# Three mixes of a layer in one run of matmuls, and new orders of work around them

## The chip, the cores and the metric

The kernel runs on one core of a Trainium2 chip. Its engines work beside each other, each on its own list of instructions in program order: TensorE (PE in the profile), VectorE (DVE), ScalarE (ACT), GpSimd (POOL) and SyncE (SP), which issues the DMAs. They meet at semaphores only. The metric is the device time of one launch in microseconds (us), as the median over runs.

## What is computed

Sixteen sequences of 112 tokens with 512 channels pass through two layers. The first is a cross attention over 375 context rows. The second is a recurrent block; what the change touches lies in it:

```python
xa = _ln(x, ln1_w, ln1_b)
sx = concatenate([state[:, 1:2] - xa[:, :1], xa[:, :-1] - xa[:, 1:]], axis=1)
xxx = tanh((xa + sx * maa_x) @ maa_w1).reshape(b, l, 5, 32)
xxx = einsum('blfd,fde->blfe', xxx, maa_w2)
xm = xa[:, :, None] + sx[:, :, None] * (maa_stack + xxx)
xk, xw, xv, xr, xg = (xm[:, :, j] for j in range(5))
w = exp(-exp(time_decay + tanh(xw @ td_w1) @ td_w2))
r, k, v, g = xr @ Wr.T, xk @ Wk.T, xv @ Wv.T, silu(xg @ Wg.T)
# out[t] = r[t] (u k[t] v[t] + s),  s = k[t] v[t] + w[t] s, per head
# group norm of out, times g, @ Wo.T, plus x; then a feed-forward part
```

The five mixes are the five slices of `xm`. Each is a small product of 32 rows (`maa_w2[f]`), an addition and a multiplication by `sx`, and an addition of `xa`.

## The kernel before

The first phase (`cross_attention`) runs over the 16 sequences; the second (`rwkv_block`) follows it on the same engines, in 17 steps n = 1 to 17. A step of the second phase works on up to four sequences at once: it makes the mixes and projections of sequence n (`pre`), the recurrence of m = n - 1 (`scans`), the group norm, output projection and feed-forward part of l = n - 2 (`post`), and the first layer norm of p = n + 1 (`more`). Step 0, the first sequence's mixes and projections, lies in the last step of the attention (`last_step` on DVE, PE and the others). Steps 3 to 15 do all of this (15 has no `more`) and are called regular here; steps 1 and 2 lack the earlier sequences. The work is cut into eight chunks' worth of tokens (`CH` = 8), so that the recurrence becomes scans over chunk sums.

Nothing plans the order at run time: each engine has a function `step` (POOL L1167, DVE L1470, ACT L1745, PE L2046) that lists its pieces by hand, and semaphores hold a piece until what it reads is there and what it overwrites has been read.

The pieces that the text follows:
- `maa_first` (L1828) and `tanh_maa` (L1560): the mixes' first product and its tanh, `th`. The rows of `th` that belong to a mix are set by `MIX_ROW`: row block r lies in partitions 32 (r mod 4) of half r // 4.
- `maa_second` (L1857): the mixes' second product for those mixes that it is called with, in turns of 128 output channels, each as two column halves of 64. Mix f goes to PSUM bank `MIX_BANK[f]` of three, after the waits in `mix_bank_free` (L1840).
- `mix` on DVE (L1261) adds the constant and multiplies by `sx`; `mix` on POOL adds `xa` and gives `xm`, of which two buffers exist.
- `decay_first` (L1870), `tanh_td` (L1569), `decay_second` (L1878), `decay_rate`, `decay_factor`: the decay w. `decay_first`, `decay_second` and mix 3 use the same bank, number 1 of the three.
- `decay_key` on DVE (L1280) multiplies the keys by powers of w; `chunk_keys_decayed` (ACT, L1634) puts them into `ktil`, which PE transposes (`transpose_keys`, L1926). `prefixes` (L1320) are running products of w, `near_products` and `near_values` the part of the recurrence inside a chunk, `attend_near` their sums over heads on PE, `chunk_sums` (L1940) the sums over chunks, `copy_sums` their way to `st`, `scan` (L1335) the recurrence over chunks, `product` (POOL and DVE) and `reduce` its output.
- `gn_mean`, `centre`, `square`, `gn_var`, `gn_rstd`, `group_norm`, `gn_affine`, `gate_output`, `project_out`: the group norm, in this order of dependence, to the output projection. `gate` (L1273) makes the gate g.
- `copy_vtok` and `spread_value`: the values by token, and 13 DMAs on SP's queue that lay them out by blocks for `chunk_sums`.

## Time and profile before

| | us |
|---|---|
| median of 3 runs | 1421.01 (1417.73 to 1424.62) |
| profiled execution | 1417.84 |
| its span | 1416.0 |
| PE busy | 1345.9 (95%) |
| DVE busy | 937.3 (66%) |
| ACT busy | 735.0 (52%) |
| POOL busy | 492.0 (35%) |

Times in the profile count from the start of the span. The second phase begins near 640 us. A busy share says nothing of who is waited for: the rows below name, behind an instruction, how long its engine was idle before it and what ended that ("<- issue" where no other engine did). A run of like instructions is one row, with the number of its records; PE shows two records for each of these matmuls in float32, and the rows of a run end a little after the next run's start, since ends overlap. The granted clock of PE is 1.00 at 2.4 GHz and 0.50 at 1.2 GHz. Bank numbers are left out of the rows' names.

### The profile page before, as it was taken

What the parts mean: (1) busy time and instruction counts of PE and PEld (TensorE: products, weight loads), DVE (VectorE), ACT (ScalarE), POOL (GpSimd) and SP (SyncE); (2) the same over time, 40 slices, a digit from 0 to 9 for tenths busy, and PEclk for the clock granted to TensorE, in tenths of its full rate; (3) what the DMA queues carried; (4) which work ended last, traced back from release to release, by engine and by line L of the source; (5) the groups of instructions that cost most, each with busy time, mean ns of one, the idle gap of its engine ahead of it and who ended that gap; (6) DMA issues with size and microseconds to landing.
All of it is one profiled execution on the core that took longest, in us unless ns stands there. A gap on an engine that the chain in (4) does not pass through costs nothing.

```text
span 1416.0 us, 42770 instructions
## 1 busy us (share of the span) xinstructions
PE 1345.9 (95%) x17120; PEld 953.0 (67%) x17120; DVE 937.3 (66%) x2431; ACT 735.0 (52%) x1772; POOL 492.0 (35%) x550
## 2 busy tenths in 40 slices
PE   4899999999999999988899999999999999999977
PEld 4777777777777777666666666766676667666634
DVE  3455555555555555447778887888788778887863
ACT  4666666766677766533334443444344434443332
POOL 2322222222222211114455444643464346434540
PEclk9999999999999999989899999999999999999979
DMA  5423222222222222213000110001100110010000
GB/s 168 140 86 107 99 69 70 73 75 75 75 75 74 75 68 73 80 48 129 22 20 9 28 28 21 10 26 27 27 5 24 27 27 5 25 28 21 6 22 14
DMA packets 47145, 73.70 MB, mean 52 GB/s; under 512 B 21413, under 2 KB 24101, under 8 KB 45445
## 3 DMA queue, kind: packets, MB, share of 16 engines
q1 hardware_dynamic: 46981, 71.24, 16.5%
q8 instruction: 136, 2.23, 0.7%
q14 instruction: 28, 0.23, 0.0%
HBM read 60.24 MB, written 7.57 MB: 48 GB/s over the span
## 4 chain that ended last, share of the span: by engine, by line
PE 49%; DVE 1%; issue 1%; ACT 0%; POOL 0%; DVEq 0%; ACTq 0%
PE b_bank L1811 16%; PE b_bank L1817 12%; PE b_bank L1922 4%; PE b_bank L1959 3%; PE b_bank L1865 3%; PE b_bank L1948 2%; PE b_bank L1975 1%; PE b_bank L1908 1%; PE b_bank L1882 1%; PE b_bank L1804 1%; PE b_bank L1875 1%; PE b_bank L1835 1%; PE b_bank L1837 1%; PE b_bank L1984 1%; PE b_bank L1966 1%
## 5 line engine op out<-in xcount | busy, mean ns | idle before, releaser
L1119 POOL TENSOR_TENSOR rst<-rp,st 128x448 f32<-128x448 f32 x192 | 194.0, 1030 | 75.4 <-DVE st L1339 49.9
L441 DVE CUSTOM_DVE_ANT_0 probs<-score_banks,unmask 112x375 f32<-112x375 f32 x256 | 124.8, 544 | 93.0 <-issue 93.0
L1111 POOL TENSOR_TENSOR xm<-mixed,xa 128x448 f32<-128x448 f32 x80 | 87.8, 1099 | 253.9 <-DVE mixed L1268 253.4
L587 ACT ACTIVATE probs<-probs,least_inv 112x375 f32<-112x375 f32 x256 | 152.4, 605 | 32.5 <-DVE least_inv L441 32.5
L458 DVE SCALAR_TENSOR_TENSOR probsT<-score_banks,least_cols 125x448 f32<-125x448 f32 x192 | 107.9, 618 | 54.2 <-PE score_banks L754 52.0
L602 ACT ACTIVATE probsT<-probsT,key_mask 125x448 f32<-125x448 f32 x192 | 114.6, 661 | 48.0 <-DVE probsT L458 47.8
L335 POOL TENSOR_TENSOR aT_lo<-whole,aT_hi 128x375 fp32r<-128x375 f32 x64 | 58.9, 921 | 194.7 <-ACT whole L568 192.6
L1268 DVE SCALAR_TENSOR_TENSOR mixed<-b_bank,vec_sb,sx 128x112 f32<-128x112 f32 x320 | 82.8, 326 | 47.6 <-PE b_bank L1865 46.1
L695 PE MATMUL ring_bank<-aT_hi,wk_lo 128*128 128x376 f32 x256 | 91.2, 356 | 2.5 <-issue 2.5
L369 POOL TENSOR_TENSOR ctx_rstd<-ctx_var_eps,a_eps_exp 125x3 f32<-125x3 f32 x16 | 13.8, 864 | 214.5 <-DVE ctx_var_eps L414 214.5
L696 PE MATMUL ring_bank<-aT_lo,wk_hi 128*128 128x376 f32 x256 | 85.5, 334 | 0.0
L697 PE MATMUL ring_bank<-aT_hi,wk_hi 128*128 128x376 f32 x256 | 85.5, 334 | 0.0
L695 PE MATMUL ring_bank<-wv_hi,aT_lo 128*126 128x512 f32 x192 | 79.3, 413 | 0.4 <-DVE wv_lo L428 0.4
L1347 DVE TENSOR_TENSOR rst<-rp,st 128x448 f32<-128x448 f32 x64 | 75.7, 1182 | 4.2 <-PE b_bank L1922 4.2
L696 PE MATMUL ring_bank<-wv_lo,aT_hi 128*126 128x512 f32 x192 | 75.9, 395 | 0.0
L697 PE MATMUL ring_bank<-wv_hi,aT_hi 128*126 128x512 f32 x192 | 75.8, 395 | 0.0
L1318 DVE TENSOR_TENSOR bv<-bv,ktil 128x392 f32<-128x392 f32 (+6 forms) x112 | 70.1, 626 | 3.8
L1550 ACT ACTIVATE xa<-b_bank,vec_sb 128x112 f32<-128x112 f32 x64 | 23.2, 442 | 86.6 <-POOL xm L1111 81.0
L754 PEld LDWEIGHTS score_banks<-query,keyT 32*125 32x125 f32 x1536 | 47.8, 183 | 30.2 <-issue 19.5
L754 PE MATMUL score_banks<-query,keyT 32*125 32x112 f32 x1536 | 59.2, 283 | 9.0 <-DVE least_inv L441 6.9
L781 PE MATMUL av_bank<-wo_sb,attnT 128*112 128x512 f32 x128 | 60.6, 617 | 4.5 <-DVE attnT L465 3.8
L1922 PE MATMUL b_bank<-rst,b_collect 128*32 128x448 f32 x512 | 58.8, 554 | 3.5 <-POOL rst L1119 3.5
(183 smaller groups left out, 3087.4 us busy)
## 6 DMA issues: line engine op xcount, KB each, us to landing
least_cols<-values_of_two_batches SPq DMA_DIRECT2D x32, 437.5 KB
ctx_tok<-in_ctx SPq DMA_DIRECT2D x16, 750.0 KB
xT_sb<-in_xT SPq DMA_DIRECT2D x16, 224.0 KB, 2.7
inv_cols<-values_of_two_batches SPq DMA_DIRECT2D x128, 28.0 KB, 3.6
x_tok<-in_x SPq DMA_DIRECT2D x16, 224.0 KB, 2.6
x_between_layers<-x_tok SPq DMA_DIRECT2D x16, 224.0 KB, 4.4
b_x<-x_between_layers SPq DMA_DIRECT2D x16, 224.0 KB, 2.9
x_post<-x_between_layers SPq DMA_DIRECT2D x16, 224.0 KB, 2.8
```

Source lines behind the costliest of these rows:

```text
L441: dve.tensor_tensor_reduce(out=probs[:, g % 2, i], in0=score_bank[0:T, i, 0:TC], in1=unmask[:, m[1]], scale=-SCALE, scalar=-LOWEST, op0=AL ...
L458: dve.scalar_tensor_tensor(out=probsT[:, g % 2, k].rearrange("p (i t) -> p i t", t=T), in0=score_bank[0:TK, :, k * T:(k + 1) * T], scalar= ...
L587: act.activation(probs[:, g % 2, i], probs[:, g % 2, i], ACT.Exp, scale=-1.0, bias=least_at(m, g, i), accum_out=sums[:, g, i:i + 1]).then_ ...
L602: act.activation(probsT[:, g % 2, k], probsT[:, g % 2, k], ACT.Exp, bias=key_mask[:, m[1], k:k + 1]).then_inc(s_expT, 1)
L695: pe.matmul(dst, ll, rh, start=start, stop=False)
L696: pe.matmul(dst, lh, rl, start=False, stop=False)
L697: return pe.matmul(dst, lh, rh, start=False, stop=stop)
L754: last = pe.matmul(score_bank[0:TK, i, k * T:(k + 1) * T], keyT[rows, m[1], g, k * TK:(k + 1) * TK], query[rows, m[1], g], start=True, sto ...
L1119: pool.tensor_tensor(by_chunk(rst[:, j % NPROD]), by_chunk(rp[:].rearrange("p c t -> p (c t)")), state_of(j), ALU.mult).then_inc(s_pprod, 1)
L1811: last = pe.matmul(dst[half, o * T:(o + 1) * T], w[:, c, o * P:(o + 1) * P][:, half], src[:, c], start=(c == 0), stop=(c == C - 1))
L1817: last = pe.matmul(dst[0:T, :], src[:, c], w[:, c], start=(c == 0), stop=(c == C - 1))
L1922: last = pe.matmul(out_bank[q * (P // QUAD):(q + 1) * (P // QUAD), 0:CT], collect[:, j], rst[:, j % NPROD], start=(r == 0), stop=(r == QUA ...
```

## The change

Nothing is computed otherwise. The fifth mix's rows move from row block 4 to 5 (partitions 32 to 63 instead of 0 to 31 of the second half), so the third, fourth and fifth mix lie in three different 32-row strips, and `maa_second` is called with all three at once. That needs bank 1 earlier, so mix 3 waits for the decay's tanh (`s_ttd`) instead of the decay's exponent (`s_etd`); `decay_second`, which writes the bank again, waits for the fourth mix on DVE, and the projection of r for the exponent. The step lists of PE, DVE, ACT and POOL are written anew, with a case `early` for steps 1 and 2 in which DVE's decay powers and gate come first. The last step of the attention has the same run of three.

```diff
+MAA_ORDER = ["maa_k", "maa_w", "maa_v", "maa_r", "maa_g"]
+LAST_ROWS = slice(MD, 2 * MD)
-MIX_ROW = [1, 2, 0, 3, 4]
+MIX_ROW = [1, 2, 0, 3, 5]
@@ PE, mix_bank_free, decay_second, project
             elif f == 3:
-                pe.wait_ge(s_etd, count(b, 1, 1))
+                pe.wait_ge(s_ttd, count(b, 1, 1))
         def decay_second(b):
+            pe.wait_ge(s_mixed, count(b, MAA, 4))
             pe.wait_ge(s_ttd, count(b, 1, 1))
-            if f < 4:
+            if f == 3:
+                pe.wait_ge(s_etd, count(b, 1, 1))
+            elif f < 4:
@@ PE, last step of the attention
-            second.maa_second((0, 0), (2,))
             second.decay_first((0, 0))
...
             weigh_values(m, 3)
+            second.maa_second((0, 0), (2, 3, 4))
+            project_out(m)
             second.decay_second((0, 0))
-            project_out(m)
             second.project((0, 0), 2, "wk", second.k_done)
-            second.maa_second((0, 0), (3, 4))
@@ PE, step (the new list, without its conditions on scans and post)
+            early = is_batch(n, 1) or is_batch(n, 2)
             maa_second(n, (0, 1))
+            transpose_keys(m)
+            if early:
+                decay_first(n)
             bonus(m); chunk_sums_free(m)
             gn_mean(l)
             chunk_sums(m)
+            if early:
+                project(n, 1, "wv", s_vmm)
             gn_var(l)
             attend_near(m, 0)
+            if not early:
+                project(n, 1, "wv", s_vmm)
             attend_near(m, 1); attend_near(m, 2)
+            if not early:
+                decay_first(n)
+            maa_second(n, (2, 3, 4))
             attend_near(m, 3)
             project_out(l)
+            decay_second(n)
             project(n, 2, "wk", s_kmm); reduce(m, 0); transpose_post(l); transpose_value(n); reduce(m, 1)
             project(n, 4, "wg", s_gmm); transpose_x(p); project(n, 3, "wr", s_rmm); reduce(m, 2)
             maa_first(p); reduce(m, 3); ffn_key(l); ffn_receptance(l); ffn_value(l)
@@ POOL, step
+            if more and not early:
+                rstd1(p)
             rec_key(m)
...
@@ DVE, step
-                prefixes(m)
                 for d in range(2, CH + 1):
                     decay_key(m, d)
+            if early:
+                gate(m)
+            near_products(m, 0)
+            if early:
+                mix(n, 0)
+                mix(n, 1)
+            near_products(m, 1); prefixes(m); near_products(m, 2)
...
```

**ACT in a regular step**, from the copy of the chunk sums (`st`) to the copy of the value projection and the scaling of the group norm (the four `sq` by `half_gn`); `ttd` is the tanh of the decay, `etd` the decay's exponent. Before:

```order
L1670 COPY st<-b_bank 128x64x8
L1670 COPY st<-b_bank 128x64x5
L1573 ACTIVATE ttd<-b_bank 64x112
...
L1685 ACTIVATE sq<-cen 128x448
L1582 ACTIVATE etd<-b_bank,vec_sb 128x112 x4
L1691 ACT_TABLE_LOAD
L1691 ACTIVATE sq<-b_bank,b_eps 128x448
L1693 ACT_TABLE_LOAD
L1693 ACTIVATE sq<-sq 128x448
L1550 ACTIVATE sq<-cen,half_gn 128x112 x4
```

After:

```order
L1682 COPY st<-b_bank 128x64x8
L1682 COPY st<-b_bank 128x64x5
L1703 ACT_TABLE_LOAD
L1703 ACTIVATE sq<-b_bank,b_eps 128x448
L1705 ACT_TABLE_LOAD
L1705 ACTIVATE sq<-sq 128x448
...
L1614 COPY v_sb<-b_bank 128x448
L1562 ACTIVATE sq<-cen,half_gn 128x112 x4
L1585 ACTIVATE ttd<-b_bank 64x112
```

The tanh of the decay stood ahead of the group norm's root; now it stands behind the whole group norm.

**PE in a regular step**, from the end of the chunk sums to the output projection (`b_wo`). `th` is the second product of mixes, `b_td` the decay's two products, `b_headmean` the group norm's mean (of `wkv`) and variance (of `sq`), `rg` the near groups. Before:

```order
L1865 MATMUL b_bank<-th,b_maa 64x112 x8
L1875 MATMUL b_bank<-xm,b_td 64x112 x4
L1975 MATMUL b_bank<-wkv,b_headmean 128x448
L1882 MATMUL b_bank<-ttd,b_td 64x112 x8
L1959 MATMUL b_bank<-rg,b_same_head 128x448 x2
L1984 MATMUL b_bank<-sq,b_headmean 128x448
L1811 MATMUL b_bank<-xm,b_wv 64x112 x32
L1959 MATMUL b_bank<-rg,b_same_head 128x448
L1811 MATMUL b_bank<-xm,b_wk 64x112 x32
L1922 MATMUL b_bank<-rst,b_collect 32x448 x4
L1865 MATMUL b_bank<-th,b_maa 64x112 x16
```

After:

```order
L2000 MATMUL b_bank<-sq,b_headmean 128x448
L1975 MATMUL b_bank<-rg,b_same_head 128x448
L1824 MATMUL b_bank<-xm,b_wv 64x112 x32
L1975 MATMUL b_bank<-rg,b_same_head 128x448 x2
L1888 MATMUL b_bank<-xm,b_td 64x112 x4
L1878 MATMUL b_bank<-th,b_maa 64x112 x24
L1975 MATMUL b_bank<-rg,b_same_head 128x224
L1830 MATMUL b_bank<-b_wo,rk 112x512 x4
L1896 MATMUL b_bank<-ttd,b_td 64x112 x8
L1824 MATMUL b_bank<-xm,b_wk 64x112 x32
```

Two runs of the mixes' second product (8 and 16 matmuls) became one of 24, directly behind the decay's first product; the mean went ahead of the chunk sums, and the decay's second product behind the output projection.

**DVE at the start of step 1**, behind the attention's last mix input (`xin`). `gk` is the keys times powers of the decay, `prefix` the running products, `rg` the near products. Before:

```order
L1257 SCALAR_TENSOR_TENSOR xin<-sx,vec_sb,xa 128x112 x4
L1277 SCALAR_TENSOR_TENSOR gate<-etd,b_bank 128x448
L1324 SCALAR_TENSOR_TENSOR prefix<-wz,chunk_first 128x540
L1290 TENSOR_TENSOR gk<-key,wz 128x392
L1290 TENSOR_TENSOR gk<-gk,wz 128x56x6
```

After:

```order
L1260 SCALAR_TENSOR_TENSOR xin<-sx,vec_sb,xa 128x112 x4
L1293 TENSOR_TENSOR gk<-key,wz 128x392
L1293 TENSOR_TENSOR gk<-gk,wz 128x56x6
...
L1280 SCALAR_TENSOR_TENSOR gate<-etd,b_bank 128x448
L1304 TENSOR_TENSOR rg<-rec,key 128x392
L1304 TENSOR_TENSOR rg<-rec,gk 128x56
L1271 SCALAR_TENSOR_TENSOR mixed<-b_bank,vec_sb,sx 128x112 x8
```

The powers moved ahead of the gate and the prefixes, and the first two mixes directly behind the first near products.

## Rows read from the trace of the kernel before

**Rows 1.** Who waited for whom, PE, 720 to 1300 us: total, times, longest.

```profile
PE b_bank L1948 <- issue: 1.8, 3, 0.8
PE b_bank L1865 <- issue: 0.9, 1, 0.9
```

**Rows 2.** Order of time, PE, one regular step: start, length, line, records, idle before.

```profile
836.70 0.60 PE L1931 MATMUL b_bank<-ident_sb,ktil 128*112 128x128 f32 x4
837.23 0.99 PE L1865 MATMUL b_bank<-th,b_maa 32*64 32x112 f32 x32
...
839.07 2.01 PE L1948 MATMUL b_bank<-vbd,kz 64*32 64x128 f32 x128
841.01 0.98 PE L1865 MATMUL b_bank<-th,b_maa 32*64 32x112 f32 x16
841.93 0.98 PE L1875 MATMUL b_bank<-xm,b_td 128*64 128x112 f32 x8
842.84 1.02 PE L1975 MATMUL b_bank<-wkv,b_headmean 128*128 128x448 f32 x2
...
844.71 1.77 PE L1959 MATMUL b_bank<-rg,b_same_head 128*128 128x448 f32 x4
846.31 0.91 PE L1984 MATMUL b_bank<-sq,b_headmean 128*128 128x448 f32 x2
847.16 3.29 PE L1811 MATMUL b_bank<-xm,b_wv 128*64 128x112 f32 x64
...
882.99 0.60 PE L1931 MATMUL b_bank<-ident_sb,ktil 128*112 128x128 f32 x4
```

**Rows 3.** Order of time, PE: the first groups of steps 3 and 15.

```profile
743.02 0.60 PE L1931 MATMUL b_bank<-ident_sb,ktil 128*112 128x128 f32 x4
...
1304.07 0.60 PE L1931 MATMUL b_bank<-ident_sb,ktil 128*112 128x128 f32 x4
```

**Rows 4.** Who waited for whom, PE, 640 to 1416 us.

```profile
PE b_bank L1931 <- ACT ktil L1641: 9.6, 2, 4.9
```

**Rows 5.** Order of time, PE: the next x's transposition, and the first keys.

```profile
638.66 0.57 PE L1804 MATMUL b_bank<-ident_sb,ln_tok 112*128 112x112 f32 x4 [1.63 <-DVE mixed L1268]
...
652.04 1.07 PE L1931 MATMUL b_bank<-ident_sb,ktil 128*112 128x128 f32 x4 [4.87 <-ACT ktil L1641]
```

**Rows 6.** Order of time, ACT, the step of rows 2.

```profile
841.15 0.99 ACT L1670 COPY st<-b_bank 128x512 f32<-128x512 f32 x2 [0.98 <-PE b_bank L1948]
842.95 0.26 ACT L1573 ACTIVATE ttd<-b_bank 64x112 f32<-64x112 f32 x1 [0.80 <-PE b_bank L1875]
...
852.30 1.60 ACT L1550 ACTIVATE sq<-cen,half_gn 128x112 f32<-128x112 f32 x4 [2.37 <-DVE cen L1378]
```

**Rows 7.** Order of time, DVE, the step of rows 2.

```profile
844.43 2.02 DVE L1339 TENSOR_TENSOR_SCAN st<-drep,st 128x896 f32<-128x896 f32 x1
...
848.89 2.85 DVE L1347 TENSOR_TENSOR rst<-rp,st 128x448 f32<-128x448 f32 x1
851.65 0.61 DVE L1378 TENSOR_TENSOR cen<-cen,sq 128x448 f32<-128x448 f32 x1
```

**Rows 8.** Order of time, PE: two of the gaps that end with "issue".

```profile
748.17 0.33 PE L1948 MATMUL b_bank<-vbd,kz 64*32 64x128 f32 x3 [0.80 <-issue]
...
1120.82 0.98 PE L1865 MATMUL b_bank<-th,b_maa 32*64 32x112 f32 x15 [0.94 <-issue]
```

**Rows 9.** Order of time, DVE and POOL, step 1.

```profile
667.60 4.05 DVE L1318 TENSOR_TENSOR bv<-bv,ktil 128x336 f32<-128x336 f32 x1
...
667.53 3.76 POOL L1119 TENSOR_TENSOR rst<-rp,st 128x448 f32<-128x448 f32 x4
```

**Rows 10.** The costliest groups: shapes, count, busy us, mean ns, idle before.

```profile
L1318 DVE TENSOR_TENSOR bv<-bv,ktil 128x392 f32<-128x392 f32 (+6 forms) x112 | 70.1, 626 | 3.8
```

**Rows 11.** Stretches, PE: length, busy us (records), granted clock, DMA share, GB/s.

```profile
748.00:751.00 3.00, 2.83 (x29) 1.00 0.04 8
...
1123.00:1126.00 3.00, 3.00 (x19) 0.50 0.00 0
```

More of the change, by code:

```diff
@@ L496, in last_step @@
             second.mix_input((0, 1))
-            second.gate((0, 0))
         def step(n, project, attend, normalise, finish):
@@ L1181, in step @@
                 product(m, 1)
-            if more:
-                rstd1(p)
+            if post:
+                gate_output(l, scan)
             if scan:
@@ L1186, in step @@
                 product(m, 4)
-            if post:
-                gate_output(l, scan)
+            if pre:
+                mix(n, 2)
             if scan:
                 product(m, 5)
-                product(m, 6)
-                product(m, 8)
             if pre:
                 mix(n, 3)
+            if post:
+                rstd2(l)
             if scan:
-                product(m, 9)
+                product(m, 6)
             if pre:
@@ L1199, in step @@
             if scan:
+                product(m, 8)
+                product(m, 9)
                 product(m, 10)
-            if more:
-                xa_state(p)
-            if post:
-                rstd2(l)
-            if scan:
                 product(m, 12)
@@ L1208, in step @@
                 product(m, 14)
+            if more:
+                xa_state(p)
         def rest():
@@ L1491, in step @@
                 finish(later(n, -3))
-            if pre:
+            if pre and not early:
                 mix(n, 0)
             if scans:
-                bonus_value(m)
-            if more:
-                stats1(p)
-            if pre:
-                mix(n, 1)
-                mix(n, 2)
+                near_products(m, 3)
             if post:
@@ L1503, in step @@
             if scans:
+                bonus_value(m)
+            if pre and not early:
+                mix(n, 1)
+            if scans:
                 scan(m)
                 near_values(m, 0)
-                product(m, 3)
             if post:
@@ L1521, in step @@
             if scans:
+                product(m, 3)
                 product(m, 7)
-            if more:
-                token_shift(p)
+            if pre:
+                mix(n, 4)
             if post:
@@ L1531, in step @@
                 shift2(l)
+            if scans:
+                product(m, 11)
+            if more:
+                token_shift(p)
+                mix_input(p)
             if scans:
@@ L1536, in step @@
                 ffn_input(l, xr2, "ffn_r", s_xr2)
-            if more:
-                mix_input(p)
-            if pre:
+            if pre and not is_batch(n, 1):
                 gate(n)
@@ L2102, in step @@
                 ffn_receptance(l)
-            if more:
-                maa_first(p)
-            if post:
                 ffn_value(l)
```

124 lines of the change are left out of this document (64 added, 60 removed).

## Prediction, made before the changed kernel was run

> **What bounds the kernel now.** I read the busy shares by stretch first, then who waits for whom, then the order of time of one step. In the second phase TensorE (PE) hardly stops. From 720 to 1300 us it waits for no other engine: the list of its waits holds only "issue", 2.7 us in four gaps [rows 1]. A regular step therefore lasts as long as PE's own groups of matmuls: from one transposition of the keys to the next, 836.70 to 882.99, 46.29 us [rows 2]. Twelve steps, from 743.02 to 1304.07, take 561.05 us [rows 3]; twelve times 46.29 is 555.48, so the gaps, with what follows them, hold 5.6 us. PE does wait at the start of the phase: 9.6 us in two waits for the chunk keys and 1.63 us for a mix [rows 4, 5]. So an edit counts if it shortens PE's list, if it puts a new wait into it, or if it shortens the start. I make the sum against the profiled execution's own 1417.84 us (span 1416.00), which lies 3.17 us below the median of the three runs, 1421.01.
>
> **The merged run: what it takes from PE.** The mixes' second product runs three times in a step now: the first two mixes together, the third alone, the last two together. The run of one mix begins at 841.01 and the next group at 841.93: 0.92 us. The run of two begins at 837.23 and, by the same distance, also fills about 0.9 us (0.99 against 0.98 with its end) for twice the matmuls [rows 2]. The mixes sit in different 32-row strips and different banks, so a second strip costs nothing that one sees. With the new rows (0, 96 and 32) the last three also sit in three strips, and I take 0.92 us for the run of three. One run less: 0.92 us off each of 13 regular steps (3 to 15).
>
> No row shows three strips of 32 by 64 at once. The nearest rows, one and two strips, give 0.92; three serial strips would give another 0.92 and take the whole gain back. The Trainium skill ("TensorE: Matmul & The Clock Gate", Part 3: Packing small matmuls) has 3.07 times the speed for four row strips, not four; as an estimate by that page, four strips take 1.3 times one, at most 0.28 us more a run, 3.6 us over 13 steps, and the sum below would be 3.9 us instead of 7.5. The two-strip row here shows no such loss, and I stay with it.
>
> **The wait that the run of three brings.** It writes bank 1, which still holds the decay's first product, so it waits until ScalarE (ACT) has taken the tanh of it. Before, the group-norm mean stood between that product and its reader; now the decay's first product is the group straight ahead. On ACT, the tanh now stands behind the scaling of the group norm.
> - At least: the first product starts at 841.93, the tanh starts at 842.95 and takes 0.26 [rows 2, 6]. It is ready 1.28 us after the product's start; the product's group fills 0.91. Wait 0.37.
> - By the chain: I count from the step's start. The key transposition, the run of two and the bonus take 2.37 as before (836.70 to 839.07), then the mean 0.95 (1.87 to 844.71 less 0.92 for the decay's second product), the chunk sums 1.94, the variance 0.85, one near group 0.80, the value projection 3.22 (3.29 with its end), two near groups 1.60, the first product 0.91: PE reaches the run at 12.64 [rows 2]. The chunk sums begin at 3.32. ACT's copy of them ends 3.07 after their start (839.07 to 842.14), 6.39 [rows 2, 6]. VectorE's (DVE) scan and first near values take 4.46 (844.43 to 848.89), 10.85; the group norm 0.61, 11.46 [rows 7]; the scaling 1.60, the tanh 0.26: 13.36 [rows 6]. Wait 0.72.
>
> I take 0.6, nearer the chain, since ACT overlaps the ends of its instructions a little. A regular step becomes 46.29 - 0.92 + 0.6, some 0.32 us shorter; over 13 steps 4.2 us (2.6 to 7.2 by the two waits). Behind the waiting run on PE are the last near group and the output projection. The projection needs the gated output, which starts when the scaling ends, 13.1, and it stands two groups behind the run: no second wait as I count. The decay's second product now also waits for the fourth mix, but the output projection covers that in steps 2 to 15.
>
> **What moves beside it.** Value transposition comes ahead of the last two projections, so the 13 block DMAs on SP's queue start earlier and the loads of x behind them too: nobody waits for those now, so 0. On GpSimd (POOL), the first layer norm's power now stands ahead of the key product; it waits for statistics that DVE computes before the step's end, and the bonus that needs the product stands third in the next step: 0, and under a microsecond a step if DVE is late. Products 8 to 14 come after all mixes; their readers, the reductions, stand later too: 0. The decay factor comes late on ACT, but ahead of the next step's decay powers by the receptance projection and more: 0.
>
> **The issue gaps.** Three of the four stand in the chunk sums, PE's densest group, one just behind [rows 1, 8]; PE waits for nothing that the profile shows. The mean, two records in 0.95 us, now stands ahead of the chunk sums, and PE stops before the run of three anyway. Between 0 and 5.6 us may go; I take 1.6, nearer none, since nothing shows what makes them.
>
> **The start.** PE's order in the attention's last step now has the run of three ahead of the output projection, so the transposition of the next x no longer waits for mixes 4 and 5: the 1.63 us [rows 5] go, the projection covers them. In steps 1 and 2 the decay powers come ahead of the gate and the prefixes, and the first mixes ahead of the transposition, so the 9.6 us shorten. But other work is late there: the first decay product directly behind the first mixes (one mix on DVE and one add on POOL lie between); in step 1 the second product waits for mix 4 with no output projection to cover it; in step 2 the mean waits for the sum of the states, now behind the prefixes and statistics, and the run of three waits for the group norm behind the value projection. Each is one or more us. Bounds: 11.2 us better if nothing replaces the waits, plus what a halved clock takes now (four transpositions take 1.07 at 652.04, 0.60 elsewhere [rows 3, 5]); 2.5 worse if, in step 1, DVE is held by POOL's products: they now run four in one stretch, and beside such a stretch one add took 4.05 us [rows 9] that takes 0.63 on average [rows 10]. I take only the 1.63.
>
> **Sum.** 4.2 + 1.6 + 1.7 = 7.5 us. 1417.84 - 7.5 = 1410.3 for a profiled execution, 1413.5 on the scale of the median.
>
> **Rivals.**
> 1. Slower: PE's new wait halves its clock in every regular step. A gap of 0.80 at 748 left the clock at 1.00 (2.4 GHz), a gap of 0.94 at 1120 was followed by 0.50 (1.2 GHz) from 1123 to 1126 [rows 8, 11]: at half speed such a stretch loses 1.5 us or more. It decides from a wait of about 0.9, with my 0.4 to 0.7 below that, and with other short stops near it perhaps sooner. Price 13 x 1.5 = 19.5: 1433. The Trainium skill ("TensorE: Matmul & The Clock Gate", A second HAM failure mode: psum-queue depth-cycling) says that frequent short idle times between groups of matmuls make the clock swing between its two levels; by that rule this rival is the likely case, and the one row of 0.94 agrees, those of 0.80 and less do not.
> 2. The start clears as well: the 9.6 us go without new waits. 1413.5 - 9.6 = 1404. For it: the powers need only the decay factor and the keys. Against it: the four late items above.
> 3. The run of three does not do what it says, or the start gets worse: strips that share time (3.6 to 12 us), or DVE held by POOL (2.5). 1417 to 1424, the middle about 1420.
>
> **Numbers.** What a measurement of this kernel can tell from no change is about 0.5%, 7.1 us; my forecast stands almost on it. Forecast 0.62, about half of it (0.33) beyond 7.1 us, 0.29 within. Clear start 0.13, faster. Run or start that fails 0.15, within. Half clock 0.10, slower. So faster 0.46, same 0.44, slower 0.10. Forecast's own range 1409 to 1418; with the clear start's upper half and the third rival, 1404 to 1424, which leaves out the half clock and the better half of the clear start, some 0.17.
>
> **What would show it.** Right: in a regular step one run of 48 records of the mixes' second product in about 0.93 us, ahead of it 0.4 to 0.7 us in which PE waits for ACT's tanh, and steps of about 46.0 us. Wrong: a granted clock of 0.50 after that wait (rival 1), no such wait and steps of 45.4 (then ACT is earlier than my chain), waits at other groups (value projection for the second mix, output projection for the gate, post transposition), or the third step beginning well before or after 743 us.

## The result, and the profile after

| | before | after |
|---|---|---|
| median of 15 runs, us | 1417.97 (1414.34 to 1424.62) | 1412.65 (1409.47 to 1416.38) |
| profiled execution: time, span | 1417.84, 1416.0 | 1411.06, 1409.2 |
| a regular step | 46.29 | 45.96 |
| twelve steps (3 to 14) | 561.05 | 551.23 |
| from the attention's last scores to step 3 | 144.49 | 149.44 |

The ratio of the two kernels' runs is 0.9958, with a 95% interval of 0.9944 to 0.9972: faster by 0.4%, 5.3 us of the medians, inside the half per cent that the prediction called no change. It named 1413.5; the median of three runs that it started from, 1421.01, lay 3.0 above that of the fifteen.

**Where it went.** The two profiled spans differ by 6.8 us, and four stretches add up to that. A step is counted from PE's first group in it: the key transposition before, the run of two mixes after.

Order of time, PE, after: the attention's last run of scores on line L742 ("the last scores" here), the first groups of steps 3 and 15. The columns are those of [rows 2], with the idle time before a group in brackets.

```profile
596.89 0.90 PE L742 MATMUL score_banks<-keyT,query 32*112 32x375 f32 x8 [1.44 <-DVE probsT L460]
...
746.33 0.99 PE L1878 MATMUL b_bank<-th,b_maa 32*64 32x112 f32 x32
...
1297.56 0.99 PE L1878 MATMUL b_bank<-th,b_maa 32*64 32x112 f32 x32
```

The same, before, for the scores (the starts of steps 3 and 15 are in [rows 3]):

```profile
598.53 1.61 PE L741 MATMUL score_banks<-keyT,query 32*112 32x375 f32 x8 [1.44 <-DVE probsT L458]
```

Up to the last scores after is 1.64 us ahead, in work that the change doesn't touch. From there to step 3 it takes 149.44 us instead of 144.49: 4.95 lost. Steps 3 to 14 take 551.23 instead of 561.05: 9.82 won. What is left, step 15 to the end, gains 0.29. So the regular steps won almost twice what the launch shows, and the start gave half of it back.

**A regular step.** PE, after, answering to [rows 2]:

```profile
839.05 0.65 PE L1947 MATMUL b_bank<-ident_sb,ktil 128*112 128x128 f32 x4
...
840.55 1.02 PE L1991 MATMUL b_bank<-wkv,b_headmean 128*128 128x448 f32 x2
841.50 2.01 PE L1964 MATMUL b_bank<-vbd,kz 64*32 64x128 f32 x128
843.44 1.02 PE L2000 MATMUL b_bank<-sq,b_headmean 128*128 128x448 f32 x2
...
850.21 0.98 PE L1888 MATMUL b_bank<-xm,b_td 128*64 128x112 f32 x8
851.66 1.01 PE L1878 MATMUL b_bank<-th,b_maa 32*64 32x112 f32 x48 [0.47 <-issue]
852.61 0.65 PE L1975 MATMUL b_bank<-rg,b_same_head 128*128 128x224 f32 x2
```

The run of three mixes fills 0.95 us (851.66 to 852.61), the run of two filled 0.92. Ahead of it PE stands idle for 0.47 us. ACT, after, answering to [rows 6], shows what it stood for:

```profile
843.58 0.99 ACT L1682 COPY st<-b_bank 128x512 f32<-128x512 f32 x2 [0.74 <-PE b_bank L1964]
...
849.82 1.60 ACT L1562 ACTIVATE sq<-cen,half_gn 128x112 f32<-128x112 f32 x4 [0.66 <-DVE cen L1381]
851.33 0.24 ACT L1585 ACTIVATE ttd<-b_bank 64x112 f32<-64x112 f32 x1
```

The tanh stands behind the group norm's scaling and ends at 851.57, the run starts 0.09 later. The profile calls this stop "issue", though an engine ended it. Who waited for whom, PE, 752 to 1300 us, answering to [rows 1]: it is the one wait left, in all twelve steps.

```profile
PE b_bank L1878 <- issue: 5.5, 12, 0.5
```

The gaps of [rows 8] are gone from these steps, and no stop halves the clock: over the whole stretch (length, busy us and records, granted clock, DMA share, GB/s) the granted clock is 1.00.

```profile
746.00:1298.00 552.00, 546.54 (x8131) 1.00 0.08 21
```

**The start.** The wait of [rows 5] at the next x's transposition is gone (636.13, without idle time), and the two waits for the keys, 9.6 us together [rows 4], too. In their place, steps 1 and 2 after:

```profile
645.43 1.00 PE L1878 MATMUL b_bank<-th,b_maa 32*64 32x112 f32 x32 [0.82 <-ACT th L1579]
...
648.70 1.57 PE L1888 MATMUL b_bank<-xm,b_td 128*64 128x112 f32 x7 [1.58 <-POOL xm L1111]
...
653.41 1.90 PE L1964 MATMUL b_bank<-vbd,kz 64*32 64x128 f32 x115 [1.46 <-DMA vbd<-vtok]
...
656.74 0.44 PE L1964 MATMUL b_bank<-vbd,kz 40*32 40x80 f32 x13 [1.42 <-issue]
...
669.26 1.76 PE L1896 MATMUL b_bank<-ttd,b_td 128*64 128x112 f32 x16 [3.32 <-DVE mixed L1271]
...
689.19 1.00 PE L1878 MATMUL b_bank<-th,b_maa 32*64 32x112 f32 x32 [1.52 <-issue]
...
692.46 1.06 PE L1888 MATMUL b_bank<-xm,b_td 128*64 128x112 f32 x7 [1.69 <-POOL xm L1111]
...
697.31 1.83 PE L1991 MATMUL b_bank<-wkv,b_headmean 128*128 128x448 f32 x2 [2.11 <-DVE wkv L1365]
699.07 3.66 PE L1964 MATMUL b_bank<-vbd,kz 64*32 64x128 f32 x128
...
712.27 1.01 PE L1878 MATMUL b_bank<-th,b_maa 32*64 32x112 f32 x48 [1.71 <-ACT ttd L1585]
```

The stop at 689.19 is again called "issue"; on DVE the gate, which now stands behind the powers, ran from 688.47 to 689.09, and the run of two overwrites the bank that the gate reads. Then the clock falls: the chunk sums at 699.07 take 3.66 us, at 841.50 2.01. Stretches of step 2, PE, after (length, busy us and records, granted clock, DMA share, GB/s):

```profile
693.00:704.00 11.00, 8.89 (x173) 0.53 0.01 1
...
713.00:717.00 4.00, 4.00 (x24) 0.57 0.00 0
```

Fifteen microseconds of step 2 lie at about half clock (0.53 and 0.57), and its keys come 57.13 us ahead of step 3's (690.12 to 747.25); before it was 48.91. A slow clock stood at this place before, too, but for less:

```profile
694.00:697.00 3.00, 2.89 (x38) 0.50 0.25 40
697.00:704.00 7.00, 7.00 (x174) 0.80 0.18 61
```

### The profile page after: what moved, and what is told of

Read it like the earlier page. It is cut to its first block, busy times and chain, and to the rows that moved or that the text cites. A ratio compares the mean times of both kernels' runs of the same rounds, so it can differ in the third digit from the quotient of the medians.

```text
span 1409.2 us, 42786 instructions
## 1 busy us (share of the span) xinstructions
PE 1329.8 (94%) x17120; PEld 936.5 (66%) x17120; DVE 929.5 (66%) x2431; ACT 734.7 (52%) x1772; POOL 492.5 (35%) x550
## 4 chain that ended last, share of the span: by engine, by line
PE 80%; DVE 8%; issue 6%; DMA 3%; SPq 1%; ACT 1%; POOL 1%; DVEq 0%; ACTq 0%; POOLq 0%
PE b_bank L1824 18%; PE b_bank L1830 12%; PE ring_bank L696 6%; PE ring_bank L697 5%; PE ring_bank L698 5%; PE av_bank L782 4%; PE b_bank L1938 4%; PE score_banks L755 4%; DVE probs L443 3%; PE b_bank L1975 3%; PE score_banks L742 2%; PE b_bank L1964 2%; PE b_bank L1878 2%; DVE probsT L460 2%; PE av_bank L768 2%
## 5 line engine op out<-in xcount | busy, mean ns | idle before, releaser
L1119 POOL TENSOR_TENSOR rst<-rp,st 128x448 f32<-128x448 f32 x192 | 210.1, 1117 | 59.6 <-DVE st L1342 57.7
L603 ACT ACTIVATE probsT<-probsT,key_mask 125x448 f32<-125x448 f32 x192 | 114.6, 661 | 47.9 <-DVE probsT L460 47.7
L1621 ACT COPY key<-b_bank 128x448 f32<-128x448 f32 x16 | 8.5, 533 | 146.9 <-PE b_bank L1824 146.9
L1321 DVE TENSOR_TENSOR bv<-bv,ktil 128x392 f32<-128x392 f32 (+6 forms) x112 | 75.8, 677 | 3.9
L1938 PE MATMUL b_bank<-rst,b_collect 128*32 128x448 f32 x512 | 66.4, 556 | 3.5 <-POOL rst L1119 3.5
L1094 POOL TENSOR_TENSOR ln_rs<-ln_ve,neg_half 112x1 f32<-112x1 f32 x16 | 9.1, 571 | 171.1 <-DVE ln_ve L1238 171.1
```

What stands on the lines that cost most here:

```text
L1119: pool.tensor_tensor(by_chunk(rst[:, j % NPROD]), by_chunk(rp[:].rearrange("p c t -> p (c t)")), state_of(j), ALU.mult).then_inc(s_pprod, 1)
L1938: last = pe.matmul(out_bank[q * (P // QUAD):(q + 1) * (P // QUAD), 0:CT], collect[:, j], rst[:, j % NPROD], start=(r == 0), stop=(r == QUA ...
```

## The experiments

All numbers are of one profiled execution, except where a median is named. "Start" is the time from the last scores to step 3's key transposition (150.36 us in the changed kernel, where it stands 0.92 us after the step's start, and 144.49 before).

| kernel | start | regular step | steps 3 to 14 | beyond 12 regular steps |
|---|---|---|---|---|
| before | 144.49 | 46.29 | 561.05 | 5.6 |
| before, again | 145.58 | 46.29 | 559.53 | 4.0 |
| changed | 150.36 | 45.96 | 551.23 | none |
| run split, pieces adjacent | 151.12 | 45.90 | 550.53 | none |
| run split, near group between | 149.10 | 46.50 | 558.49 | 0.5 |
| first product earlier | 147.78 | 46.27 to 46.35 | 557.04 | 1.4 |
| near group ahead of the run | 147.70 | 45.68 | 549.04 | 0.9 |
| no special lists | 148.72 | 45.96 | 551.25 | none |
| special list on POOL alone | 146.96 | 45.96 | 551.91 | 0.4 |
| before, mean first | 144.67 | 46.49 | 558.90 | 1.0 |

The start differs by 3 to 4 us between kernels whose lists for steps 1 and 2 are nearly the same (147.7 to 151.1); regular steps repeat to 0.02. So steps are read from one execution, starts only where several agree.

**Is it the merged run?** First the run cut in two, the pieces left next to each other:

```diff
-                maa_second(n, (2, 3, 4))
+                maa_second(n, (2,))
+                maa_second(n, (3, 4))
```

> The changed kernel with its run of three mixes cut in two again, the third mix alone and then the fourth and fifth, in the same place; the waits on semaphores and all lists are otherwise those of the changed kernel. Theory (three strips work beside each other, and the run costs 0.95 us only once): the first, uncovered run takes its own 0.92 us, in which the decay's tanh arrives, so the wait of 0.47 us in front of the run goes: a regular step grows by 0.92 - 0.47 = 0.45 us, from 45.96 to about 46.4, and the span by 13 times that, from 1409.2 to about 1415. Rival (the run of three takes its strips one after the other and another part of the new lists gives the gain): the step stays at about 45.96 or becomes shorter, since the wait goes and nothing is added.

The step took 45.90 us, where the theory said 46.4. PE, this kernel:

```profile
852.54 0.98 PE L1888 MATMUL b_bank<-xm,b_td 128*64 128x112 f32 x8
853.45 1.49 PE L1878 MATMUL b_bank<-th,b_maa 32*64 32x112 f32 x48
854.87 0.65 PE L1975 MATMUL b_bank<-rg,b_same_head 128*128 128x224 f32 x2
```

The third mix starts without a stop, and both pieces together fill 1.42 us (853.45 to 854.87), not 1.84. The tanh ends at 853.89 here; from there to the end is 0.98, as long as the run of three takes. So a piece overlaps with its neighbour whether or not they are one call, and the cut undid nothing. Then the same cut with a group of all 128 rows between:

```diff
-                maa_second(n, (2, 3, 4))
+                maa_second(n, (2,))
             if scans:
                 attend_near(m, 3)
+            if pre:
+                maa_second(n, (3, 4))
```

> The changed kernel with the run of three cut in two and the last near group, which uses all 128 rows, between the pieces: third mix, near group, fourth and fifth mix. (With the two pieces next to each other a regular step took 45.9 us, no longer than with the run in one.) Theory (strips of different mixes work beside each other whenever their matmuls stand next to each other, in one call or in two, and this is what the change bought): with a full-height group between them each piece takes its 0.92 us alone. First product's end 12.07, third mix to 12.99, near group to 13.47, the other two to 14.39, where the output projection stands at 14.04 now: a regular step takes 45.96 + 0.35 = 46.3 us. Rival (the merged run bought nothing, the step became shorter by something else in the lists): 45.9 as with the pieces next to each other.

46.50 us: 0.54 more than the changed kernel and 0.60 more than the same pieces side by side. PE, this kernel:

```profile
853.75 0.98 PE L1878 MATMUL b_bank<-th,b_maa 32*64 32x112 f32 x16
854.66 0.65 PE L1975 MATMUL b_bank<-rg,b_same_head 128*128 128x224 f32 x2
855.23 1.00 PE L1878 MATMUL b_bank<-th,b_maa 32*64 32x112 f32 x32
856.16 3.69 PE L1830 MATMUL b_bank<-b_wo,rk 128*112 128x512 f32 x8
```

Each piece now takes its own 0.91 to 0.93. Having the three mixes stand together is what saves. (It is 0.19 above the forecast of 46.3, since the near group and the projection behind it take 0.57 and 3.62 from start to start, not 0.48 and 3.52.)

**Is the stop the tanh, and what is behind it?** The decay's first product moved up on PE, its tanh on ACT:

```diff
@@ PE step, regular
+                decay_first(n)
                 project(n, 1, "wv", s_vmm)
...
-            if pre and not early:
-                decay_first(n)
@@ ACT step
+                tanh_td(n)
                 copy_value(n)
             if post:
                 gn_affine(l)
             if pre:
-                tanh_td(n)
                 copy_key(n)
```

> The changed kernel with the decay's first product ahead of the value projection on PE in the regular steps, and its tanh on ACT ahead of the copy of the value projection. Theory (the 0.47 us stop ahead of the run of three is the wait for the decay's tanh, which the chunk sums' way over ACT and DVE and the group norm's scaling make late): the stop goes, the run follows the near group at once, a regular step takes 45.96 - 0.47 = 45.5 us and the span about 1403. Rival A (the stop is the engine's own, since the profile ends it with issue, or is the wait for the copy of the value projection): the stop stays at about 0.4 us and so does the step. Rival B (the stop is what keeps the gaps in the chunk sums away, since instructions catch up in it): the stop goes, but gaps of 0.8 us or more come back in the chunk sums, and twelve steps take 12 times 45.5 plus several us.

The stop went, so it was the tanh; but the step took 46.27 to 46.35 us, 0.3 to 0.4 longer than with the stop. PE, this kernel:

```profile
851.80 1.03 PE L1878 MATMUL b_bank<-th,b_maa 32*64 32x112 f32 x48
...
853.50 3.69 PE L1830 MATMUL b_bank<-b_wo,rk 128*112 128x512 f32 x8
857.75 0.99 PE L1896 MATMUL b_bank<-ttd,b_td 128*64 128x112 f32 x16 [0.56 <-DVE mixed L1271]
```

The first product, now ahead of the value projection, made the near groups behind it later (850.10, 10.22 us into the step by the key transposition; 9.46 in the changed kernel). DVE's near values and then its mixes follow them, and PE waits for the fourth mix at the decay's second product. None of the three expectations held whole: the cause of the stop is confirmed, and the price came back as a wait that none named.

So a cover was needed that delays nobody: the last near group, moved on PE from behind the run to ahead of it.

```diff
+            if scans:
+                attend_near(m, 3)
             if pre:
                 maa_second(n, (2, 3, 4))
-            if scans:
-                attend_near(m, 3)
```

> The changed kernel with the last near group (0.48 us on PE) moved from behind the run of three mixes to in front of it, so that it stands between the decay's first product and the run, on PE alone. In the changed kernel the near group's input is ready 12.33 us after the step's start (end of the second near values on DVE), the first product ends at 12.07, and the gated output that the projection needs is ready at 13.59. Theory (the stop in front of the run is the wait for the tanh, and behind it PE's next limits are the near values and the gate): the near group starts at 12.33, the run at 12.81, the output projection at 13.76 instead of 14.04: a regular step takes 45.96 - 0.28 = 45.68 us, thirteen steps 3.6 us less. Rival A (the whole stop of 0.47 goes, as by the tanh alone): 45.49. Rival B (each microsecond that PE saves there is lost again at the mixes, as when the first product stood before the value projection): 45.96 or more, with a wait for the fourth mix in front of the decay's second product.

45.68 us, as counted. PE, this kernel:

```profile
849.27 0.98 PE L1888 MATMUL b_bank<-xm,b_td 128*64 128x112 f32 x8
850.27 0.62 PE L1975 MATMUL b_bank<-rg,b_same_head 128*128 128x224 f32 x2
850.81 1.03 PE L1878 MATMUL b_bank<-th,b_maa 32*64 32x112 f32 x48
851.77 3.69 PE L1830 MATMUL b_bank<-b_wo,rk 128*112 128x512 f32 x8
```

**What makes the gaps go?** The kernel before was profiled again, and then with the mean ahead of the chunk sums and a near group in the mean's old place.

> The kernel before once more, unchanged, for its gaps. In its first profile four regular steps of twelve hold a gap that ends with issue, all in or behind the chunk sums: the steps that begin at 743, 883, 1115 and 1211 us take 47.38, 47.08, 49.11 and 47.11 us, the others 46.29 to 46.31. Theory A (the gaps belong to places in PE's program): the same four steps, the 3rd, 6th, 11th and 13th, take longer again. Theory B (they fall at random): other steps, another number of them. Neither says what it costs the changed kernel, where no step has one.

Its steps 3, 6, 11 and 14 were long again (47.47, 47.31, 47.27 and 46.73 us), and step 8 took 46.70. The first four are the steps that were long in the first profile; the last of them is the 14th, which begins at 1257, and the expectation misnames it. The gaps belong to places in PE's program.

```diff
             if post:
                 gn_mean(l)
             if scans:
                 chunk_sums(m)
             if pre:
                 maa_second(n, (2,))
                 decay_first(n)
-            if post:
-                gn_mean(l)
+            if scans:
+                attend_near(m, 0)
             if pre:
                 decay_second(n)
```

> The kernel before with one thing of the change alone: the group norm's mean stands ahead of the chunk sums on PE, and the first near group takes its place between the decay's two products. Theory (PE's gaps that end with issue come from the two densest runs standing next to each other, and the mean between them gives the instruction supply time): no gap of 0.8 us in steps 3 to 14, twelve steps take 12 times 46.29 = 555.5 us instead of 561.05, span about 1410.4. Rival (the gaps fall at random in any execution, or go with the stop ahead of the run of three): gaps of 0.8 us or more remain in the chunk sums, twelve steps take 557 us or more.

Between the two: gaps only in steps 3 and 11 (0.34 and 0.68 us beyond the usual), 1.0 us in all instead of 4 to 5.6. The step itself grew by 0.20, since two near groups take more apart than together (0.95 and 0.85 instead of 1.60), so the twelve steps took 558.90. Of the kernels with the mean first, those with the stop lose 0.4 us or nothing; those without it lose 0.5 to 1.4, except the run split with its pieces side by side, which has no gap either (the table). The fourth corner, the stop without the mean:

```diff
-            if post:
-                gn_mean(l)
             if scans:
                 chunk_sums(m)
+            if post:
+                gn_mean(l)
...
-            if post:
-                gn_var(l)
             if scans:
                 attend_near(m, 0)
+            if post:
+                gn_var(l)
```

> The changed kernel with the group norm's mean back behind the chunk sums on PE, and the variance one near group later, so that the mean has a near group behind it. It completes a square: gaps that end with issue, by whether the mean stands ahead of the chunk sums and whether a regular step has the stop in front of the run of three. Neither (the kernel before): 4 to 5.6 us lost over twelve steps, always in the same four steps. Mean alone: about 1 us. Both: none. Theory (the mean, two long matmuls ahead of 128 records in 1.94 us, is what helps most): with the stop alone, gaps of 0.3 us or more come back in the chunk sums of those steps (3, 6, 11, 14), about 2 us or more in all. Rival (the stop alone is enough, since PE's instructions catch up in it): no gap. The step itself grows beside that, since the group norm is about 2 us later: a wait for the gated output or the variance, which is not what is asked here.

PE, this kernel, step 11:

```profile
1144.46 0.40 PE L1964 MATMUL b_bank<-vbd,kz 64*32 64x128 f32 x4 [1.12 <-issue]
...
1147.76 1.79 PE L1975 MATMUL b_bank<-rg,b_same_head 128*128 128x448 f32 x2 [1.94 <-ACT st L1682]
```

One gap, of 1.12 us, in step 11; none in the other three. So the stop alone is not enough, and the theory's four gaps did not come either. The comparison is not clean: a near group so early waits for ACT's copies of the chunk sums, 1.94 to 2.05 us in each of eleven steps, and a step takes 47.9 to 51.5 us (time 1452.83). That the kernel before has smaller gaps with the mean ahead (and the near group in its place) one execution shows; what the stop adds stays open.

What the gaps are, the traces' lists of DMAs tell. Beside the kernel's own transfers they hold transfers of 16 KB marked "instruction" on queue q8: 65 from 740 to 1300 us before. For each of them PE has 254 records of matmuls and weight loads in that time, no other engine more than 26. One of them, before, from 745.2 to 745.4 us (packets, MB, share of 16 engines):

```profile
q8 instruction: 1, 0.02, 43.5%
```

It runs from 745.27 to 746.66, and the gap of [rows 8] in this step ends at 748.17, 1.51 us behind it. In steps 3 to 14 of all fourteen profiles there are 19 gaps called "issue" beside the stops ahead of the run of three, and each ends 1.2 to 1.5 us behind the end of such a transfer; so does the stop of 1.42 us in step 1 of the changed kernel (transfer to 655.23, stop to 656.74). So PE seems to run out of instructions there: the times agree in all cases; that these transfers are PE's is inferred from the counts, and no experiment moved them alone. In the four long steps before, a transfer starts between 0.30 us ahead of the chunk sums' start and 0.84 behind it. With the mean ahead it starts 0.70 to 1.53 ahead of them in these steps, in the changed kernel 1.84 to 2.07. The position alone doesn't decide: step 8 has it at 0.36 behind, and a gap in one of the two executions of the kernel before.

**What loses the start?** First the special lists of steps 1 and 2 taken away on DVE, PE and POOL:

```diff
-            early = is_batch(n, 1) or is_batch(n, 2)
+            early = False
@@ last step of the attention, DVE
             second.mix_input((0, 1))
+            second.gate((0, 0))
@@ DVE step
-            if pre and not is_batch(n, 1):
+            if pre:
                 gate(n)
```

> The changed kernel without its special lists for steps 1 and 2: the case early is never true, so these steps use the regular lists, and the gate stands again at the end of each step. Theory (the special lists put new waits into the two steps, for the sum of the states, for mixes and for the block DMAs, and each lets the granted clock fall): step 2 comes close to the 48.9 us that it takes in the kernel before, step 1 waits more for the keys, and together they are 3 to 6 us shorter than in the changed kernel: span 1403 to 1406. Rival (the waits come from the regular part of the new lists, which all steps share): steps 1 and 2 take as long as in the changed kernel or longer, since the wait of 4.9 us for the chunk keys comes back twice: span 1409 to 1419. Regular steps stay at 45.96 us with both.

Step 2 fell from 57.13 to 52.35 us, step 1 rose from 43.65 to 45.68 and began later; the start took 148.72 us, 1.6 less than in the changed kernel, which is within what equal lists differ by. The span of 1413.5 is the rival's, but the theory's point for step 2 and the rival's wait for the keys (1.94 and 1.33 us, not 4.9) both missed, since another wait came. PE and POOL, this kernel, step 1:

```profile
658.54 1.76 PE L1925 MATMUL b_bank<-rk,bonus_w 128*64 128x112 f32 x16 [7.45 <-POOL rk L1130]
```

```profile
656.47 0.81 POOL L1095 TENSOR_TENSOR ln_rs<-ln_ve,neg_half 112x1 f32<-112x1 f32 x1 [17.05 <-DVE ln_ve L1239]
657.25 1.15 POOL L1130 TENSOR_TENSOR rk<-rec,key 128x448 f32<-128x448 f32 x1
```

The first layer norm's power stands ahead of the key product on POOL and holds it up until DVE's statistics come. So POOL's special case is needed with this order of the other engines. It alone (`early` kept on POOL, false on DVE and PE, the gate as above):

> The kernel without the special lists for steps 1 and 2, but with POOL's part of them kept: there the first layer norm's power stands behind the key product again in these two steps. Without any special list the bonus waited 7.45 us in step 1 and 4.29 us in step 2 for the key product, which stood behind that power on POOL. Theory (POOL's part is needed, DVE's and PE's parts cost time): both waits go; the chunk sums of step 1 then start when the block DMAs land, about 3.5 us earlier, and step 2 loses up to 4 us: from the last scores of the attention to the first transposition of step 3's keys 141 to 146 us, against 150.4 in the changed kernel and 148.7 without any special list. Rival (DVE's and PE's parts are needed as well: the waits come back at the next groups): 148 us or more. Regular steps 45.96 with both.

Both waits for the key product went, and the start took 146.96 us, between the two expectations: new waits stand at the chunk sums for the block DMAs (2.22) and in step 2 at the mean for the sum of the states. PE, this kernel:

```profile
698.12 1.83 PE L1992 MATMUL b_bank<-wkv,b_headmean 128*128 128x448 f32 x2 [2.28 <-DVE wkv L1366]
699.88 3.66 PE L1965 MATMUL b_bank<-vbd,kz 64*32 64x128 f32 x128
```

The mean waits at that place with either set of lists, and the chunk sums behind it run at half clock. In step 2 alone it can go behind them:

```diff
-            if post:
+            if post and not is_batch(n, 2):
                 gn_mean(l)
             if scans:
                 chunk_sums(m)
+            if is_batch(n, 2):
+                gn_mean(l)
```

Three kernels were timed: the near group ahead of the run; that with the mean's place and POOL's special list alone; that with the mean's place and all special lists.

> The kernel with the last near group between the decay's first product and the run of three, timed. Its profile had regular steps of 45.68 us and twelve of them in 549.04 us, 2.2 us less than in the changed kernel, whose median is 1412.65. Theory (the steps are what counts, the start and the end differ from one execution to the next by some us): ratio to the kernel before 0.994 with the median near 1410. Rival (what a step saves is lost at the start of the block, where the near group waits in steps 1 and 2): ratio 0.996, as for the changed kernel.

> That kernel with the special lists for steps 1 and 2 kept on POOL alone, and in step 2 the mean behind the chunk sums, so that they cover its wait of 2.28 us for the sum of the states. Theory (the start of the block pays for PE's waits, and DVE's and PE's special lists add to them): from the last scores to step 3's keys about 145.5 us (150.4 in the changed kernel, 147.7 in the run before this with the near group between), the wait for the mean under 0.5 us; median near 1408, ratio to the kernel before 0.992 to 0.994. Rival (the waits are taken over by other groups of step 2): 147 us or more at the start, and no faster than the other timed kernel.

> The kernel with the near group between and the mean of step 2 behind the chunk sums, but with the special lists for steps 1 and 2 on all three engines as in the changed kernel. It lies between the two timed kernels: against the one with the near group alone (1409.5) it adds the mean's place, against the one with POOL's special list alone (1403.7) it adds DVE's and PE's lists. From the last scores to step 3's keys those two took 147.7 to 148.9 and 143.5 us. Theory (both parts cost: PE's wait of 1.6 us for the sum of the states, and the waits that DVE's and PE's special lists bring): about 146 us, the wait in front of the mean under 0.5 us, median near 1407. Rival A (the mean's place alone made the gain): 143 to 144.5 us, median near 1404. Rival B (the lists alone made it): 147.5 us or more, median near 1409.

| kernel | median of 6 | ratio to before (95%) | start, step 2 in the profile |
|---|---|---|---|
| near group ahead | 1409.52 | 0.9943 (0.9926 to 0.9960) | 148.86, 55.63 |
| and mean behind in step 2, all special lists | 1405.17 | 0.9910 (0.9891 to 0.9929) | 148.97, 52.16 |
| and mean behind in step 2, POOL's alone | 1403.66 | 0.9901 (0.9880 to 0.9922) | 143.52, 50.50 |

The first came out as its theory said. The third beat its theory (1408 and 145.5 us at the start), though new waits did come: in its step 2 the mean has none, but the variance waits 1.34 us and the value projection 2.01. The second lies between its theory and rival A by the median and at rival B by the start. The profiles of the first and second are of their slowest runs (1412.3 and 1408.15), and the second has a step 1 of 47.96 us against 42.87. By the medians the mean's place gives 4.4 us, where the two intervals just touch; step 2 became 3.47 shorter. Whether DVE's and PE's special lists cost anything beside it can't be told (0.9901 against 0.9910, the intervals overlap). PE, the second kernel, the mean without a wait:

```profile
701.46 3.08 PE L1964 MATMUL b_bank<-vbd,kz 64*32 64x128 f32 x128
704.47 1.02 PE L1991 MATMUL b_bank<-wkv,b_headmean 128*128 128x448 f32 x2
```

The third is the fastest kernel of the study, 1403.66 us against 1412.65 for the changed one.

## Why the prediction was right in the time and wrong in two steps

- **The merged run:** right. 0.92 us a run was forecast, also for three strips; it took 0.95. The Trainium skill ("TensorE: Matmul & The Clock Gate", Part 3: Packing small matmuls) gave up to 0.28 us more a run by the estimate in the prediction; this trace shows 0.03.
- **The wait it brings:** right in place and cause, 0.47 against 0.6 (0.37 to 0.72). The tanh came as the chain said (13.45 us into the step against 13.36: it ended at 851.57, and the step began with the run of two at 838.12). The terms that the chain names add up to 13.32; the other 0.04 is ACT's start behind the group norm. PE reached the run later than counted (13.07: 0.47 ahead of 851.66, against 12.64), because several groups take 0.06 to 0.12 longer in their new neighbourhood: a variance of 0.93 instead of 0.85, two near groups of 1.70 instead of 1.60. No second wait followed, as said. The step became 0.33 us shorter; 0.32 was forecast.
- **The gaps:** mis-sized. "I take 1.6, nearer none, since nothing shows what makes them" failed: in steps 3 to 14 all went, 5.6 us of the profile before (4.0 in its repetition). The trace of before did hold what they go with, the instruction transfers: each gap ends 1.2 to 1.5 us behind one. The mean ahead of the chunk sums, which the prediction named but did not price, comes with an earlier transfer (by its place against the chunk sums); with it the kernel before lost 1.0.
- **The start:** wrong in its sign. "I take only the 1.63" failed. That wait went as said, and so did the 9.6 us for the keys, but the late items that the prediction listed came in full: 1.58 and 1.69 for the first decay product, 3.32 for a mix, 2.11 for the sum of the states, 1.71 for the tanh. With them came others that it did not have, above all the gate that holds the bank of the first mixes (1.52), the chunk sums' wait for the block DMAs (1.46), which it had put at 0 ("nobody waits for those now"), and the stop of 1.42 behind an instruction transfer. The clock fell behind several of them: 4.95 us lost, and the third step began at 746.33, not near 743, which the prediction had named as a sign of being wrong. The range given to it, 11.2 better to 2.5 worse, was too narrow on the bad side, since its bad end priced one mechanism, DVE held by POOL, and not the sum of the waits that were listed ahead of it. That mechanism did not come: beside POOL's four products of 4.09 us (from 660.40) DVE's additions took 0.55 to 0.74. The third rival had the start getting worse, but by that mechanism and by 2.5. (The 0.63 that it compares with 4.05 is a mean over seven shapes; the same shape averages 0.73.)
- **What moves beside it:** the zero for POOL's power ahead of the key product holds in regular steps. Without the special case for steps 1 and 2 it would have cost waits of 7.45 and 4.29 us.
- **Rival 1, the half clock:** did not come. Twelve stops of 0.47 us leave the granted clock at 1.00. Its limit of about 0.9 us was read from two rows and does not hold either: in the kernel with the mean behind, a stop of 2.05 left the clock at 1.00. The rule of the Trainium skill ("TensorE: Matmul & The Clock Gate", A second HAM failure mode: psum-queue depth-cycling), that frequent short idle times make the clock swing, this trace does not bear out at this length of stop.
- **Sum:** 4.2 for the run, 1.6 for the gaps and 1.7 for the start were forecast. (Unrounded these are 4.16, 1.6 and 1.63, 7.4 and not 7.5; and the third rival's 12 us would reach 1425.5, not 1424. Neither changes a class.) By the profiles steps 3 to 14 gave 9.8: 12 times 0.33 (4.0), 5.6 for the gaps, 0.3 since steps 3 and 14 are a little shorter than the rest. The end gave 0.3, and the start lost 5.0. That makes 5.2, near the 5.3 of the medians; 1.64 before the last scores, in work that is the same in both, fills up the 6.8 of the spans. Two errors of opposite sign left the total near the forecast. That the time itself hit within a microsecond (1412.65 for 1413.5) is luck besides: 7.5 us off the median of fifteen runs would have been 1410.5. And of the classes, faster (0.46) had been held a little likelier than the one that came, no change (0.44).

## What to carry to other kernels

Before a piece is moved ahead to cover a wait, count who comes later by it: the first product cost more than the stop it removed, and the last near group, for which nobody waited there, brought 0.28 us a step. Where a pipeline's first steps lack some of its pieces, go through each wait of the regular order again for those steps and ask what covers it there, since the mean that is free in a regular step cost some 4 us in the second (4.4 by the medians, 3.5 in step 2 of the profiles). Where an engine stops and no other engine explains it, look at the instruction transfers in the list of DMAs. When a term has several late items, its bad end is their sum with the slower clock behind them.

## What was not expected of the hardware

- The clock does not follow from the length of a single stop. In the kernel with the mean behind, stops of about 2 us stand in eleven steps; the granted clock behind them (the same columns as above) was 0.57 behind one of 2.04 us, and 1.00 behind one of 1.95 and one of 2.05:

```profile
803.00:807.00 4.00, 4.00 (x31) 0.57 0.00 0
...
852.00:856.00 4.00, 2.58 (x28) 1.00 0.00 0
...
1099.00:1103.00 4.00, 4.00 (x64) 1.00 0.02 4
```

- The first feed-forward projection of the last sequence, behind the same wait of 3.31 us, takes 3.29 us at a granted clock of 1.00 in the changed kernel and 6.24 us at 0.53 in the one with the first product earlier, with the same matmuls. The first row is of the changed kernel, the second of the other. So the spans of two single executions can differ by 3 us at a place that the edits leave as it was.

```profile
1394.61 3.29 PE L1824 MATMUL b_bank<-xk,b_wfk 128*64 128x112 f32 x64 [3.31 <-DVE xk L1413]
```

```profile
1400.51 6.24 PE L1824 MATMUL b_bank<-xk,b_wfk 128*64 128x112 f32 x64 [3.31 <-DVE xk L1413]
```

- Matmuls on different 32-row strips overlap across the border of two runs: the two pieces side by side filled 1.42 us, with 128 rows between them 0.91 and 0.93 of their own.
- PE stops in or just behind its densest group, 0.17 to 1.12 us at a time and only in steps 3, 6, 8, 11 and 14, most likely for lack of instructions: the transfer of 16 KB that precedes each such stop ends 1.2 to 1.5 us ahead of PE's next matmul.
